# One matmul for residual and router logits, with x brought in by an identity matmul, in a transformer block on eight cores

## The diff under test

The projection writes x2 and the gate product of it in one PSUM region of 136 columns for each tile. `begin_project` multiplies the turned x with [identity, centred gate weights], and the projection adds the head outputs times [gated Wo, gated Wo times centred gate weights]. `fold` makes the combined weights. The mean needs no subtraction before the gate product, as the gate weights are centred. x2 stays in PSUM: the statistics, the logits and a copy of the own half are read from there. Gone are `add_residual`, the steps `centred` and `route`, `copy_turned` and the tile x2_turned. The order of the work on all engines and the table of banks are also changed; the slot of a unit's probabilities follows the order of exponentials.

```diff
-WARM_UP = (0, 1)
+WARM_UP = (0,)
+            pe.wait_ge(in_x, 16)
+            for t in range(T):
+                last = pe.transpose(tiles_of(bank_of("xt", 0))[:, t, :], x_sb[:, t, :], ident)
+            last.then_inc(full[bank_of("xt", 0)], 1)
...
+            when_full(act, "xt", 0)
+            act.copy(x_t[:, :, :].rearrange("p t n -> p (t n)"), bank[:, bank_of("xt", 0), :]).then_inc(free[bank_of("xt", 0)], 1)
...
+                elif name == "fold":
+                    if g == 0:
+                        pe.wait_ge(wo_ready, 1)
+                        pe.wait_ge(scaled_ready, 1)
+                        pe.transpose(bank[:, k, 0:D], wo_gated, ident)
+                        last = pe.matmul(bank[:, k, D:ROUTED], minus_half[:, 0:1].to_broadcast([128, 128]), gate_scaled[:, :],
+                                         start=True, stop=True)
+                    else:
+                        when_read(pe, "fold", 0)
+                        pe.matmul(bank[:, k, 0:E], wo_turned[:, :], gate_centred, start=True, stop=True)
+                        pe.wait_ge(mod_ready, 3)
+                        last = pe.matmul(bank[:, k, E:2 * E], modulate[:, 1, 0:1].to_broadcast([128, 128]), gate_sb,
+                                         start=True, stop=True)
...
                 elif name == "project":
-                    pe.wait_ge(wo_ready, 1)
+                    when_read(pe, "fold", 1)
                     when_read(pe, "normed", g)
                     for n, t in enumerate(tiles_in(g)):
-                        last = pe.matmul(bank[:, k, n * 128:(n + 1) * 128], o_t[:, t, :], wo_gated[:, :],
-                                         start=True, stop=True)
-                elif name == "centred":
-                    pe.wait_ge(centred_ready, GROUPS[g].stop)
-                    for n, t in enumerate(tiles_in(g)):
-                        last = pe.transpose(bank[:, k, n * 128:(n + 1) * 128], x2_centred[:, t, :], ident[:, :])
-                elif name == "route":
-                    pe.wait_ge(scaled_ready, 1)
-                    when_read(pe, "centred", g)
-                    for n, t in enumerate(tiles_in(g)):
-                        last = pe.matmul(bank[:, k, n * E:(n + 1) * E], x2_turned[:, t, :], gate_scaled[:, :],
-                                         start=True, stop=True)
+                        last = pe.matmul(x2_in(g)[:, n, :], o_t[:, t, :], wo_routed[:, :], start=False, stop=(t == tiles_in(g)[-1]))
...
+            def begin_project(g):
+
+                when_free(pe, "project", g)
+                when_read(pe, "xt", 0)
+                when_read(pe, "fold", 0)
+                for n, t in enumerate(tiles_in(g)):
+                    pe.matmul(x2_in(g)[:, n, :], x_t[:, t, :], ident_gate[:, :], start=(n == 0), stop=False)
...
             finish("heads", 2)
-            keep_warm(3)
+            begin_project(2)
+            spread_early(0)
+            spread_early(1)
             finish("normed", 2)
             keep_warm(2)
             finish("project", 2)
-            spread_early(0)
-            spread_early(1)
-            keep_warm(2)
-            finish("centred", 2)
-            keep_warm(2)
-            finish("route", 2)
+            keep_warm(7)
             turn_halves()
-            keep_warm(7)
+            keep_warm(4)
```

VectorE, with the order of its last part:

```diff
             def centre(g):
                 tiles = GROUPS[g]
-                when_read(dve, "project", g)
-                for t in range(tiles.start, tiles.stop):
-                    dve.bn_stats(stats[:, 1, t, :], x2[:, t, :]).then_inc(x2_stats, 1)
+                when_full(dve, "project", g)
+                for n, t in enumerate(range(tiles.start, tiles.stop)):
+                    dve.bn_stats(stats[:, 1, t, :], x2_in(g)[:, n, 0:D]).then_inc(x2_stats, 1)
...
+            def take_fold(n):
+
+                k = bank_of("fold", n)
+                when_full(dve, "fold", n)
+                if n == 0:
+                    dve.tensor_copy(wo_turned[:, :], bank[:, k, 0:D])
+                    dve.scalar_tensor_tensor(out=gate_centred, in0=bank[:, k, D:ROUTED], scalar=2.0 / D, in1=gate_scaled[:, :],
+                                             op0=ALU.mult, op1=ALU.add).then_inc(free[k], 1)
+                else:
+                    dve.tensor_copy(wo_routed[:, D:ROUTED], bank[:, k, 0:E])
+                    dve.tensor_copy(logit_shift[:, :], bank[:, k, E:2 * E]).then_inc(free[k], 1)
...
             norm_output(2)
-            take_affinity(0)
-            take_affinity(1)
-            add_residual(2)
-            centre(2)
             rank_early(0, 0)
             rank_early(0, 1)
+            centre(2)
             rank_early(0, 2)
             take_logits(2)
             rank_early(1, 0)
-            rank_early(1, 1)
             take_affinity(2)
-            rank_early(1, 2)
...
             rank_rest(0)
             place_tokens(0)
+            rank_early(1, 1)
+            rank_early(1, 2)
             rank_rest(1)
```

ScalarE, the order from the last exponentials on:

```diff
             exponentiate(8, 3)
-            exponentiate(9, 0, 3)
+            second_part(0)
+            exponentiate(9)
             copy_normed(1)
-            exponentiate(9, 3)
             exponentiate(10)
-            soften(0)
             copy_out(5)
-            copy_turned(1)
+            first_part(1)
+            copy_own(1)
+            soften(1)
+            second_part(1)
             copy_out(6)
-            second_part(0)
-            soften(1)
-            first_part(1)
             copy_normed(2)
-            copy_turned(2)
-            copy_own()
+            first_part(2)
             soften(2)
+            copy_own(2)
             copy_halves()
-            second_part(1)
-            first_part(2)
             second_part(2)
             load_silu()
```

More of the change, by code:

```diff
@@ L49 @@
 WEIGHED = [(0,), (1,), (2,), (3, 4), (5, 6), (7, 8), (9, 10)]
+WEIGH_ORDER = (0, 1, 2, 3, 4, 5, 6, 7, 8, 9, 10)
+EXP_ORDER = (0, 1, 2, 3, 4, 6, 5, 7, 8, 9, 10)
 OUT_OF_GROUP = (0, 3, 5, 7)
@@ L68 @@
 AFTER_EARLY = 3 + E + T + 2 * SETS
+ROUTED = D + E
 SMALL = AFTER_EARLY + T
@@ L75 @@
 BANKS = """
[L76 to L92, removed]
+    modulation:0=3 xt:0=6 xn:0=7 xn:1=2 k:0=0 k_turned:0=4 q:0=5 q_turned:0=6 k:1=1
@@ new lines @@
+    k_turned:1=3 max:0:0=0 max:0:1=2 max:0:2=4 max:0:3=7 q_turned:1=5 q:1=6 max:1:0=1
+    max:1:1=3 max:1:2=0 max:1:3=5 max:2:0=2 max:2:1=4 max:2:2=7 max:2:3=1 turn:0=6
+    gates:0=3 exp:0:0=0 exp:0:1=5 exp:0:2=6 exp:0:3=2 v:0=4 turn:1=7 max:4:0=0
+    max:4:1=1 max:4:2=5 max:4:3=6 exp:1:0=3 exp:1:1=7 exp:1:2=4 exp:1:3=2 turn:2=0
+    max:5:0=1 max:5:1=5 max:5:2=3 max:5:3=6 out:0=7 max:3:0=0 max:3:1=4 max:3:2=2
+    max:3:3=1 exp:2:0=5 exp:2:1=7 exp:2:2=3 exp:2:3=6 max:6:0=0 max:6:1=4 max:6:2=2
@@ new lines @@
+    max:6:3=5 turn:3=1 out:1=7 max:7:0=3 max:7:1=6 max:7:2=0 max:7:3=1 exp:3:0=4
+    exp:3:1=7 exp:3:2=2 exp:3:3=5 out:2=3 max:10:0=4 max:10:1=6 max:10:2=7 max:10:3=0
+    exp:4:0=2 exp:4:1=3 exp:4:2=1 exp:4:3=5 fold:0=4 heads:0=2 turn:4=6 out:3=3
+    max:8:0=7 max:8:1=1 max:8:2=4 max:8:3=5 fold:1=2 normed:0=6 exp:6:0=0 exp:6:1=7
+    exp:6:2=1 exp:6:3=2 project:0=3 turn:5=4 exp:5:0=6 exp:5:1=5 exp:5:2=0 exp:5:3=7
+    max:9:0=1 max:9:1=2 max:9:2=4 max:9:3=6 exp:7:0=5 exp:7:1=0 exp:7:2=7 exp:7:3=1
@@ L93 @@
+    out:4=3 exp:8:0=2 exp:8:1=4 exp:8:2=5 exp:8:3=6 turn:6=0 exp:9:0=7 exp:9:1=1
+    exp:9:2=0 exp:9:3=2 heads:1=4 out:5=5 normed:1=3 exp:10:0=6 exp:10:1=7 exp:10:2=4
+    exp:10:3=1 project:1=0 out:6=2 heads:2=5 project:2=2 spread:0=0 spread:1=7
+    normed:2=5 idle:0=3 halves:0=4
 """
@@ L168, in build @@
         weights = sb("weights", [128, E, EXPERT_WIDTH])
-        ident = sb("ident", [128, 128])
+        ident_gate = sb("ident_gate", [128, ROUTED])
+        ident, gate_centred = ident_gate[:, 0:D], ident_gate[:, D:ROUTED]
         ident_b = sb("ident_b", [128, 128], BF16)
@@ L179, in build @@
         gates = sb("gates", [128, D + 1])
-        wo_gated = sb("wo_gated", [128, D])
+        wo_routed = sb("wo_routed", [128, ROUTED])
+        wo_gated = wo_routed[:, 0:D]
+        wo_turned = sb("wo_turned", [128, D])
+        x_t = sb("x_t", [128, T, D])
         stats = sb("stats", [128, 2, T, 6])
@@ L294, in when_read, with x2_in, slot_of, when_weighed @@
             engine.wait_ge(free[k], earlier + 1)
+        def x2_in(g):
+            n = GROUPS[g].stop - GROUPS[g].start
+            return bank[:, bank_of("project", g), 0:ROUTED * n].rearrange("p (t n) -> p t n", t=n)
+        def slot_of(u):
+            return EXP_ORDER.index(u) % 4
+        def when_weighed(engine, u):
+            group = [w for w, units in enumerate(WEIGHED) if u in units][0]
+            if u == WEIGHED[group][-1]:
+                when_full(engine, "out", group)
+            else:
+                open_units = [v for v in WEIGH_ORDER if v not in [units[-1] for units in WEIGHED]]
+                engine.wait_ge(weighed, open_units.index(u) + 1)
         def width(u):
@@ L444, in _ @@
             pair_late_queries()
```

(128 more changed lines are left out.)

39 lines of the change are left out of this document (9 added, 30 removed).

## The computation

```python
h = layernorm(x) * (1 + ca) + sa
x = x + ga * attention(h, Wq, Wk, Wv, Wo)          # causal, rope, softmax
h = layernorm(x) * (1 + cb) + sb
logits = einsum('bsd,ed->bse', h, gate_w)
affinity = softmax(logits)                          # over the experts
gating, idx = top_k(affinity.T, 128)                # per expert, over the tokens
x_in = h[idx]
x_e = (silu(x_in @ w_gate) * (x_in @ w_up)) @ w_down
x = x + gb * scatter_add(gating * x_e, idx)
```

## Baseline

| | |
|---|---|
| measured time, median of 3 runs | 112.37 us (112.24 to 112.48) |
| profiled execution's own time | 112.15 us |
| span of its slowest core | 110.3 us |
| TensorE matmul busy | 99.6 us (90%) |
| VectorE busy | 76.9 us (70%) |
| ScalarE busy | 53.2 us (48%) |
| GpSimd busy | 35.6 us (32%) |
| granted TensorE clock, mean of the slowest core | 1.000 |

### Profiler output for the unedited kernel

How to read it: one execution, slowest core, us unless ns; L and a number is a source line. 1 busy time by engine, 2 the same in 40 slices (tenths; PEclk the granted TensorE clock), 3 DMA queues, 4 the chain that set the end, 5 groups by cost and what they waited for, 6 DMA issues and landing times. The chain is left out here.

```text
span 110.3 us, 4001 instructions; the slowest of 8 cores (109.7 to 110.3 us)
## 1 busy us (share of the span) xinstructions
PE 99.6 (90%) x1610; PEld 79.4 (72%) x1610; DVE 76.9 (70%) x267; ACT 53.2 (48%) x122; POOL 35.6 (32%) x90
## 2 busy tenths in 40 slices
PE   0469999999999999999999998699999999999980
PEld 0337688887876757678887543598889998899950
DVE  4954669977978698792231599839788797888241
ACT  4530936177072552888977327724243233432600
POOL 6150079431417221175234066300321404214210
PEclk9999999999999999999999999999999999999999
DMA  2975000004220344016645200033041230000001
GB/s 58 201 173 188 0 0 6 3 0 125 44 81 6 119 125 119 0 26 149 180 137 135 109 0 0 6 119 102 20 125 19 99 98 27 6 0 0 9 0 48
DMA packets 3762, 7.34 MB, mean 67 GB/s; under 512 B 544, under 2 KB 1056, under 8 KB 3744
## 3 DMA queue, kind: packets, MB, share of 16 engines
q1 hardware_dynamic: 3600, 7.07, 23.6%
q10 hardware_dynamic: 144, 0.01, 0.1%
HBM read 6.95 MB, written 0.13 MB: 64 GB/s over the span
## 5 line engine op out<-in xcount | busy, mean ns | idle before, releaser
L1174 DVE TENSOR_REDUCE maxima<-bank 128x1 f32<-128x384 f32 (+3 forms) x44 | 25.4, 634 | 5.9 <-PE bank L715 5.9
L527 ACT ACTIVATE probs<-bank 128x512 f32<-128x512 f32 (+1 forms) x44 | 21.3, 565 | 11.5 <-PE bank L729 11.5
L400 POOL TENSOR_SCALAR_AFFINE_SELECT probs<-probs 128x512 f32<-128x512 f32 x15 | 9.3, 635 | 19.9 <-ACT probs L527 19.3
L711 PE MATMUL bank<-k_sets,q_pairs 32*128 32x256 f32 (+3 forms) x128 | 14.0, 461 | 0.2
L729 PE MATMUL bank<-q_pairs,k_sets 32*128 32x128 f32 x320 | 13.1, 285 | 0.2
L729 PEld LDWEIGHTS bank<-q_pairs,k_sets 32*128 32x128 f32 x320 | 11.0, 186 | 1.2 <-issue 0.9
L1322 DVE SCALAR_TENSOR_TENSOR beats<-bank,affinity,later 128x512 bf16<-128x512 f32 (+3 forms) x24 | 11.7, 544 | 0.0
L788 PE MATMUL bank<-probs,v_sb 128*32 128x128 f32 x320 | 10.8, 276 | 0.0
L478 POOL CAST y_parts<-y 128x64 bf16<-128x64 f32 x7 | 1.7, 236 | 25.9 <-DVE y L1373 25.9
L635 ACT ACTIVATE x_exp<-bank,modulate 128x128 f32<-128x128 f32 x8 | 3.7, 458 | 12.3 <-PE bank L988 12.3
L1016 PE MATMUL bank<-x_exp,weights 128*128 128x128 f32 x64 | 9.2, 287 | 0.3 <-ACT x_exp L635 0.3
(11 more groups left out here) (152 smaller groups left out, 174.4 us busy)
## 6 DMA issues: line engine op xcount, KB each, us to landing
weights<-in_expert_w SPq DMA_DIRECT2D x16, 320.0 KB, 3.0
rope_sb<-in_rope SPq DMA_DIRECT2D x2, 256.0 KB, 7.2
x_sb<-in_x SPq DMA_DIRECT2D x1, 256.0 KB, 2.8
attn_sb<-in_attn_w SPq DMA_DIRECT2D x1, 256.0 KB, 6.2
wmod_sb<-in_wmod SPq DMA_DIRECT2D x1, 256.0 KB, 7.2
wmod_sb<-in_wmod SPq DMA_DIRECT2D x1, 128.0 KB, 2.8
attn_sb<-in_attn_w SPq DMA_DIRECT2D x1, 128.0 KB, 7.0
out_x<-result SPq DMA_DIRECT2D x1, 128.0 KB, 1.8
```

Of the source, the lines that this page charges most:

```text
L400: last = pool.affine_select(out=w, in_=w, compare_op=ALU.is_ge, fill=0.0, base=0, pattern=[[0, RT], [1, 128]], channel_multiplier=-1)
L527: act.activation(probs[:, u % 4, i, 0:width(u)], bank[:, bank_of("exp", u, i), 0:width(u)], ACT.Exp, scale=SCALE).then_inc(free[bank_of("e ...
L711: last = pe.matmul(at[:, n, :], q_pairs[rt, j // 2, t * 128:(t + 1) * 128], k_sets[rt, j, 0:128 * (t + 1)], start=(n == 0), stop=False)
L1174: dve.tensor_reduce(to, scores, AX.X, ALU.max).then_inc(free[bank_of("max", u, i)], 1)
```

## On the chip

| | before | after |
|---|---|---|
| median time | 112.31 us (112.22 to 112.48, 4 runs) | 114.54 us (113.36 to 114.92, 4 runs) |
| profiled execution's own time | 112.15 us | 114.42 us |
| spans of the eight cores | 109.7 to 110.3 us | 110.7 to 112.7 us |
| granted TensorE clock by core | 0.998 to 1.000 | 0.982 on core 2, 0.996 to 1.000 on the others |

A forecast was written before the change was run, and what follows sets the result against it. TensorE was taken to bound attention and experts, with a latency chain between. Terms: -1.0 + 0.3 + 0.9 - 0.5 - 0.2 + 0.3 = -0.2 us, or -0.4 with warm matmuls partly hidden: 112.0 us, range 111.0 to 112.9.

The forecast's parts named there:

- looser slots and banks: In the sum of the forecast: looser slots and banks were to gain 0.2 us.
- The tail's shortening: Group 2, projection read to logits: 2.80 us before, estimated 1.8 us for the steps that remain, a gain of about 1.0 us.
- The late copy of the last head outputs: ScalarE, group 2: the copy stands behind the second part of xn for group 1, which waits for GpSimd; 0.3 us lost.
- The four warm matmuls: TensorE, ahead of the last affinities' spread: about 0.95 us of matmuls; with the turned halves, spread some 0.9 us late.
- The 0.5 us given back: Around the last spread: expert 1's early ranking gone ahead of it and a gather not waiting for xn return about 0.5 us.
- The added matmuls: Attention: identity matmuls of groups 0 and 1 and the fold cost some 0.3 us more than the transposes and gate matmuls removed.
- The way that was named for a slower time: ScalarE's moved work delays the last exponentials by 0.9 us; with the warm matmuls no tail gain remains: 112.9 us; slower, chance 0.26.

## Looking back

### Why the prediction was wrong

The forecast was 112.0 us with a range up to 112.9, more likely than not a gain; measured were 114.54 us against 112.31, a ratio of 1.0162 (1.0083 to 1.024).

**The main cause is an order on VectorE's queue that stops TensorE near 48 us, and the clock that falls behind it.** The new order takes the statistics of group 0 (tiles 0 and 1) ahead of adding the turned row maxima of units 7 and 8 to the queries. That addition frees the bank that the third row of the scores of unit 9 needs. From the first scores of unit 9 to the weighing of unit 5, TensorE took 4.49 us on a core at full clock where it had taken 3.15, although 0.86 us of its work there was gone: 2.2 us lost. Undoing that order alone gave 112.60 us, 1.94 us below the changed kernel, of a median loss of 2.23; making it alone in the kernel before, where no matmul is added, gave 113.03 against 112.26 us. The Trainium skill, page "Perfetto Trace Analysis", section "Tensor Engine Instruction (MATMUL, LD_WEIGHTS)", calls VectorE's and ScalarE's queues strict FIFOs. The trace agrees: the 0.27 us addition ran at 47.62 us, behind all of the statistics from 45.82 on.

**The failed step: looser slots and banks were put down as a gain of 0.2 us, and the new order on VectorE at nothing.** The prediction read no row between 44 and 50 us. With the order put back the stretch still takes 3.92 us. Two things in it are read from the traces, and no run took them apart. The new table of banks isn't looser there: the fourth row of the scores of unit 9 now waits 0.59 us until ScalarE has read the scores of unit 5 out of its bank, a wait that the kernel before does not have. And the shift and the transposes of the centred x, 0.86 us, filled a wait: in the kernel before, the banks for the scores behind them came free only at 47.66 (ScalarE) and 47.71 us (VectorE), and these scores started at 47.81. So taking that work away gave nothing there.

**The clock was left out.** One of five executions of the changed kernel had no core below 0.995, and it took 113.36 us, the quickest; in the others one to four cores had a mean clock of 0.980 to 0.985 and ended about 1.7 us later. In the profiled one core 2 was granted 0.54 from 50.3 to 54 us, right behind the stand. With only ScalarE's order changed and the stand left as it was, eight of ten executions had such cores; with VectorE's order put back, and the stretch 0.6 us shorter, none of ten. The Trainium skill, page "TensorE: Matmul & The Clock Gate", Part 1, describes a gate that grants 1.2 or 2.4 GHz by how busy the engine has been recently, and says that the place where full clock sets in varies from run to run. The trace agrees as far as it goes: its rows show clocks of 0.50 and 1.00 and stretches between only where one switches; the switch here is the other one, down, and of eight cores with the same program only some fall. Why just these do is open.

**The tail's shortening was right, and undersized.** From the read of the projection of group 2 to its logits, a gain of about 1.0 us was forecast; it went from 2.80 to 1.38 us, so 1.42.

**The late copy of the last head outputs was right in mechanism and sized at 0.3 us.** In ScalarE's new order it stands behind a part of the normed x of tile 2, which waits for GpSimd. It cost 0.74 us: with that copy put ahead, the quickest execution fell from 113.36 to 112.62.

**The four warm matmuls were blamed wrongly.** The forecast had them (matmuls whose result nobody reads) delay the spread of the last affinities by some 0.9 us. The spread does start late, 68.81 - 67.62 = 1.2 us behind the affinities, but not for these matmuls. In the kernel with both queue orders put right (VectorE's addition ahead of the statistics, ScalarE's copy of the last heads ahead of xn), leaving them out brought the spread no sooner: it started 1.24 us behind the turning of the own half of x2 with and without them. Four of five executions then took 114.86 to 115.33 us with cores at half clock for a time, and one 112.34, beside a median of 112.03 with them. What holds the spread is, by the code, ScalarE's copy of the turned halves: TensorE waits there until every bank is read, and this copy is the last to end, 0.42 us before the spread in both.

**The 0.5 us given back was too much.** Part of it was a gather that no longer waits for xn. From the last ranking of expert 0 to its first gather matmul it took 70.02 - 68.39 = 1.63 us before and 70.72 - 69.14 = 1.58 us after, so that part gave 0.05; TensorE waited there for VectorE's one-hot matrix as well, 0.50 us before and 0.31 after. The other part, an early ranking moved away, was not taken apart.

**The added matmuls were sized at 0.3 us.** The second scores of unit 5 start at 45.82 instead of 45.02, 0.8 us late, on a core where TensorE was level with before at 38.8 us, ahead of the first fold matmul. The gate matmuls taken out at 49.72 give 0.5 of it back, which leaves 0.3 for the fold and group 0 if all of the 0.8 is theirs. No run measured these matmuls alone.

**The way that was named for a slower time was another one.** It had ScalarE's moved work delay the last exponentials. ScalarE's busy time from 50 to 60 us went only from 8.55 to 8.70 us, and the last exponentials waited for TensorE's scores (0.25 us at 58.02). No run put that work back.

With the two queue orders put right the changed kernel takes 112.03 us, a ratio of 0.9978 (0.9963 to 0.9992). So the change as a whole can give about 0.2 us. It isn't shown which part of it does: on core 7 of that kernel the last ranking of expert 0 starts at 68.39 us, as in the kernel before, so the tail's 1.42 us is used up ahead of it, about 1.2 of it as the last head outputs are copied at 61.40 and not at 60.19.

### What to carry to other kernels

When a change rewrites the order of an engine's queue, list for each moved instruction which buffer it frees and who waits for that buffer, and read the timeline there, even if the change is aimed at another stage. Work that is removed from a full engine gives nothing where it filled a wait: look at what the next instruction would have waited for. Before a filler matmul is called a cost, check what the instruction behind it waits for; and price a new stand of TensorE not by its length alone but also by the half clock that can follow. When a table of buffers is laid out anew, look for each use at who frees the buffer and when.

### What the runs showed of the hardware

- In a program whose eight cores do the same, a stretch with a wait partly filled with short matmuls (TensorE busy 2.90 of 3.70 us from 46.6 to 50.3 us) was followed by half clock on one to four cores in four of five executions of the changed kernel. In the profiled one it was core 2 alone, and six of the other seven have nearly the same row for the stretch (busy 2.90 to 2.98 us). With VectorE's order put back, TensorE was busy 3.29 of the same 3.70 us, and no core fell in ten executions.
- One such fall of the changed kernel lasted from about 50.6 to 54 us; a core that had one ended about 1.7 us late. After the wait without the four warm matmuls a fall lasted from about 68.5 to 78.7 us on core 6, although TensorE was busy for 7.87 of the 8 us from 70 to 78. That core ended at 113.1 us, beside 110.0 on core 0.
- Four matmuls of 512 columns, 1.03 us of work whose result nobody reads, ran inside a wait and delayed nothing behind them. Without them every one of five executions had cores below 0.99, and four of them took about 3 us longer; with them one of eleven had (the one of 124.62 us).
